# First layer's adjacency product as three fp32r passes, its input split into halves on GpSimd

### What does this kernel compute?

```python
def _L0_gnn_ref(x, W1, W2, b):            # W1 = W2 = adj, so C - A is b alone
    A = jnp.einsum('od,bdn->bon', W1, x)
    C = jnp.einsum('od,bdn->bon', W2, x) + b[None, :, None]
    pre = A[:, :, None, :] + (C - A)[:, :, :, None]
    return jnp.max(jax.nn.relu(pre), axis=-1)
...
x = _layernorm(x + _L0_gnn_ref(x, adj, adj, L0_gnn_b), axis=-1)
x = _layernorm(x + _L1_gnn_ref(x, adj, L1_gnn_weight, L1_gnn_bias), axis=-1)
x = _layernorm(x + _L2_gnn_ref(...), axis=-1)     # attention masked by adj, 8 heads of 32
x = _layernorm(x + _L3_gnn_ref(...), axis=-1)     # attention with an additive mask
```

### What was edited?

The adjacency matrix, transposed, is split once at the start: its upper half by a copy on ScalarE, its lower half by a subtraction on VectorE. In each turn, GpSimd splits the loaded x0 (128x512) by two new instructions: a multiplication by a tile of ones that writes the upper half as fp32r, and, after it, a subtraction that writes the lower half. They stand on GpSimd between the normalisation of unit 0 of attention "a" and `power("n0")`. TensorE's single fp32 matmul becomes three fp32r matmuls of 128x512 into the same bank, which wait for the split instead of the load. The halves of x0 have buffers of their own, two deep.

```diff
+        x0h = halves("x0h", [P, 2, PAIR, D])
+        adjTh = halves("adjTh", [P, N])
...
                 wait_bank(pe, "A0", i, rep)
-                pe.wait_ge(x_loaded[p], (i - p) * 8 + 16)
-                pe.matmul(bank("A0")[:, :], adjT[:, :], x0[:, p, :, :],
-                          start=True, stop=True).then_inc(done["A0"], 1)
+                if rep == 0:
+                    pe.wait_ge(s_adjTh, 2)
+                pe.wait_ge(x0_split, i + 1)
+                for part, (w, x) in enumerate(((0, 0), (1, 0), (0, 1))):
+                    last = pe.matmul(bank("A0")[:, :], adjTh[w][:, :], x0h[x][:, p, :, :],
+                                     start=(part == 0), stop=(part == 2))
+                last.then_inc(done["A0"], 1)
...
+            act.wait_ge(s_adjTc, 1)
+            act.copy(adjTh[0][:, :], adjT[:, :]).then_inc(s_adjTh, 1)
             split_weights(0, 1)
...
+            dve.wait_ge(s_adjTh, 1)
+            dve.wait_ge(s_adjTc, 1)
+            dve.tensor_tensor(adjTh[1][:, :], adjT[:, :], adjTh[0][:, :].bitcast(F32),
+                              ALU.subtract).then_inc(s_adjTh, 1)
...
+            def split_x0(i, rep):
+
+                if not runs("L0", rep):
+                    return
+                p = rep % 2
+                pool.wait_ge(x_loaded[p], (i - p) * 8 + 16)
+                if rep >= 2:
+                    pool.wait_ge(done["A0"], i - 1)
+                pool.tensor_tensor(x0h[0][:, p, :, :].rearrange("p b (c n) -> p (b c) n", n=P),
+                                   x0[:, p, :, :].rearrange("p b (c n) -> p (b c) n", n=P),
+                                   ones[:, :].unsqueeze(1).to_broadcast([P, PAIR * DC, P]), ALU.mult).then_inc(x0u_made, 1)
+                pool.wait_ge(x0u_made, i + 1)
+                pool.tensor_tensor(x0h[1][:, p, :, :], x0[:, p, :, :], x0h[0][:, p, :, :].bitcast(F32),
+                                   ALU.subtract).then_inc(x0_split, 1)
...
                 normalise("a", 0, "a_tail", i, rep)
+                split_x0(i, rep)
                 power("n0", "L0", i, rep)
                 add_bo(i, rep)
                 power("no", "a_out", i, rep)
                 normalise("a", 1, "a_tail", i, rep)
...
+            pool.wait_ge(s_ones, 1)
             engine_program(pool, body)
```

More of the change, by code:

```diff
@@ L164, in gnn_stack_kernel @@
         s_adjTc = sem("adjT_copied")
+        s_adjTh = sem("adjT_halves")
+        x0u_made = sem("x0_upper")
+        x0_split = sem("x0_split")
         s_bvwo = sem("bvwo_done")
```

### What does the profiler show before the change?

One profiled execution on the slowest core, in us unless ns is written; L12 is line 12 of the kernel. 1 busy time (PEld: TensorE's weight loads), 2 busy tenths in 40 slices (PEclk: granted clock), 3 DMA queues, 4 the chain that ended last, 5 costly groups with the idle time before them and its releaser, 6 DMA issues.

```text
span 1714.2 us, 57474 instructions
## 1 busy us (share of the span) xinstructions
PE 1629.8 (95%) x18309; PEld 1435.0 (84%) x18309; DVE 1474.7 (86%) x7635; ACT 1453.7 (85%) x5448; POOL 1128.6 (66%) x1350
## 2 busy tenths in 40 slices
PE   5899999999999999999999999999999999999975
PEld 4688888888888888888888888888888888888864
DVE  5688899898899899889889889989889989988863
ACT  3698988988988988888888898898898898888864
POOL 2567667667667667766766766766766766776552
PEclk9899999999999999999999999999999999999986
DMA  3000000000000000000000000000000000000000
GB/s 103 14 9 26 26 18 18 24 18 18 24 21 15 24 24 12 24 24 12 24 24 12 24 24 18 18 24 18 18 24 22 15 24 24 12 24 13 8 14 19
DMA packets 38636, 37.20 MB, mean 22 GB/s; under 512 B 3264, under 2 KB 38336, under 8 KB 38592
## 3 DMA queue, kind: packets, MB, share of 16 engines
q1 hardware_dynamic: 38592, 36.65, 6.9%
HBM read 19.86 MB, written 16.78 MB: 21 GB/s over the span
## 4 chain that ended last, share of the span: by engine, by line
PE 24%; POOL 24%; issue 20%; ACT 17%; DVE 12%; POOLq 1%; SPq 1%; DMA 0%; DVEq 0%; ACTq 0%
POOL E_c_sb L975 11%; ACT E_c_sb L600 10%; PE S L384 6%; ACT pT_sb L613 4%; PE PT L430 4%; PE GB L370 4%; PE S L370 3%; DVE nt_c_sb L770 3%; PE GB L384 3%; PE S L410 3%; PE GB L448 2%; POOL rstd_nc L992 2%; POOL x1b L980 2%; POOL x2b L980 2%; POOL ox L1046 2%
## 5 line engine op out<-in xcount | busy, mean ns | idle before, releaser
L600 ACT ACTIVATE E_c_sb<-nt_c_sb,nmax_c 128x128 f32<-128x128 f32 x1024 | 397.3, 396 | 4.0 <-DVE nmax_c L770 4.0
L600 ACT ACTIVATE E_a_sb<-nt_a_sb,nmax_a 128x128 f32<-128x128 f32 x1024 | 397.6, 400 | 1.2 <-DVE nmax_a L770 1.2
L975 POOL TENSOR_TENSOR E_c_sb<-E_c_sb,rinv_c 128x1024 f32<-128x1024 f32 x128 | 242.9, 1898 | 219.0 <-DVE rinv_c L781 219.0
L613 ACT COPY pT_sb<-PT 128x512 f32<-128x512 f32 x512 | 287.8, 589 | 72.6 <-PE PT L430 72.5
L975 POOL TENSOR_TENSOR E_a_sb<-E_a_sb,rinv_a 128x1024 f32<-128x1024 f32 x128 | 242.9, 1897 | 91.2 <-DVE rinv_a L781 91.2
L770 DVE CUSTOM_DVE_ANT_0 nt_c_sb<-S,bias_c 128x128 f32<-128x128 f32 x1024 | 226.0, 286 | 9.4 <-issue 8.1
L770 DVE CUSTOM_DVE_ANT_0 nt_a_sb<-S,bias_a 128x128 f32<-128x128 f32 x1024 | 226.1, 287 | 6.8 <-issue 3.6
L600 ACT ACTIVATION_READ_ACCUMULATOR E_a_sb<-nt_a_sb,nmax_a 128x1 f32 x1024 | 203.2, 198 | 0.0
L600 ACT ACTIVATION_READ_ACCUMULATOR E_c_sb<-nt_c_sb,nmax_c 128x1 f32 x1024 | 199.0, 194 | 0.0
L430 PE MATMUL PT<-ident,E_a_sb 128*128 128x128 f32 x1024 | 165.4, 285 | 3.5 <-POOL E_a_sb L975 3.5
L430 PEld LDWEIGHTS PT<-ident,E_a_sb 128*128 128x128 f32 x1024 | 112.0, 142 | 64.2 <-POOL E_a_sb L975 48.7
(11 more groups left out here) (148 smaller groups left out, 5184.2 us busy)
## 6 DMA issues: line engine op xcount, KB each, us to landing
x<-in_x_dram SPq DMA_DIRECT2D x64, 256.0 KB, 2.7
out_dram<-out_sb SPq DMA_DIRECT2D x64, 256.0 KB, 2.2
nt_a_sb<-in_L_gnn_w_qkv_dram SPq DMA_DIRECT2D x1, 768.0 KB, 6.3
nt_c_sb<-in_L_gnn_weight_dram SPq DMA_DIRECT2D x1, 256.0 KB, 3.1
nt_c_sb<-in_L_gnn_w_proj_dram SPq DMA_DIRECT2D x1, 256.0 KB, 6.8
nt_c_sb<-in_L_gnn_Wq_dram SPq DMA_DIRECT2D x1, 256.0 KB, 7.1
nt_c_sb<-in_L_gnn_Wk_dram SPq DMA_DIRECT2D x1, 256.0 KB, 7.3
E_c_sb<-in_L_gnn_Wv_dram SPq DMA_DIRECT2D x1, 256.0 KB, 7.0
```

Source lines behind the costliest of these rows:

```text
L600: last = act.activation(E[L][:, u, h, :], nt[L][:, u, h, :], ACT.Exp, scale=-1.0, bias=nmax[L][:, u, h:h + 1], accum_out=esum[L][:, u, h:h ...
L613: act.copy(pT[u][b][:, :, :], PT[b][:, :, :]).then_inc(pT_copied[L][b], 1)
L975: pool.tensor_tensor(E[L][:, u, :, :], E[L][:, u, :, :], rinv[L][:, u, :].unsqueeze(2).to_broadcast([P, UNIT_HEADS, N]), ALU.mult).then_in ...
```

### How fast was the old version?

| | before |
|---|---|
| time, median of 3 runs | 1711.78 us (1711.52 to 1714.37) |
| the profiled execution's own time | 1715.99 us |
| its span | 1714.2 us |
| mean granted TensorE clock | 0.984 |
| busy: TensorE / VectorE / ScalarE / GpSimd | 95% / 86% / 85% / 66% |
| first layer's product (L494), busy | 68.3 us |
| normalisation of E_a on GpSimd (L975), busy, mean of one | 242.9 us, 1897 ns |

### What did the forecast say?

TensorE is busy 95%, but the turn hangs as much on GpSimd's second normalisation of attention "a"; 61 turns x 2.45 = 149 us plus some 3 at the start, 1712 + 152 = 1864 us, range 1825 to 1885.

### What happened to the run time?

Run time went up by 15.8%.

The kernel after takes 1984.32 us (median of 4 runs, 1977.89 to 1987.98), before 1712.8 us beside it: ratio 1.1581, 95% interval 1.1547 to 1.1614, so about 271 us slower.

The account below looks back on a forecast made before the run.

Parts of the forecast that it names:

- Which chain sets the turn: GpSimd's second normalisation of attention "a" ends at 808.12, TensorE's transposes start at 808.17: slack about nothing.
- The price of the two instructions: Two added GpSimd instructions over 128x512, each 1.29 us like the existing addition, with hand-over about 2.6 us per turn.
- How much of it comes back per turn: The loop closes over GpSimd's delay, nearly all returns each turn: 61 x 2.45 = 149 us, plus some 3 at the start.
- TensorE's pace after the wait: Behind the second unit's transposes TensorE runs about nine microseconds without a gap to the scores; no slower clock was forecast.
- What the three passes save: On TensorE 0.82 us replace 0.89 us, 4 us in all, but this only lengthens the wait for E_a.

### Why was the prediction wrong?

It forecast slower and named the right chain, but 1864 us where 1984.32 were measured, above its range of 1825 to 1885. The missing 120 us are TensorE's clock: it falls to its lower level behind the new wait in nearly every turn, and with that wait filled with useless matmuls the clock stays up and the kernel takes 1860.8 us.

- **Which chain sets the turn: right.** The prediction said that GpSimd's normalisation of the second unit of attention "a" ends just when TensorE needs it for that unit's transposes, so that time inserted ahead of it is lost. After the change TensorE idles 161.0 us there instead of 3.5 us, 2.6 us in each turn of the middle. With the two GpSimd instructions alone, and the product in fp32 as before, the kernel took 1954.6 us beside 1714.4.
- **The price of the two instructions: right.** Forecast 1.29 us each, measured 1.30 and 1.29 us.
- **How much of it comes back per turn: right, a little high.** Forecast 61 turns of 2.45 us and 3 us at the start, 152 us in all. With the stall filled by nine extra matmul passes, which leaves GpSimd's delay as it is and keeps the clock at 0.986, the kernel took 1860.8 us beside 1714.4: 146 us. The turn grew from 25.44 us (801.21 to 826.65) to 27.69 us (876.19 to 903.88), by 2.25: 2.59 us are added ahead of the transposes (6.96 to 9.55 us), and 0.34 us are won back behind them (18.48 to 18.14 us). So a turn lost 0.2 us less than forecast. The total came as near as it did in part because this kernel also lost 12.0 us by the start of the 59 repeating turns (100.79 against 88.80 us), where the forecast has 7.9 us; the changed kernel lost 7.7 us by then (96.49 us).
- **TensorE's pace after the wait: the step that failed.** The prediction took the matmuls behind the stall at their old durations. In the changed kernel, the granted clock falls to its lower level, 1.2 GHz, behind the stall of 2.6 us in 56 of the 59 repeating turns: pairs of 256-column passes start every 0.43 us instead of 0.24 us for some microseconds. From the transposes to the next turn's normalisation it takes 19.64 or 20.95 us, with a mean clock of 0.91 or 0.85, where 18.14 us suffice at full clock. That is 1.5 to 2.8 us per turn. The three turns of the same trace in which the clock stayed up behind the same stall took 27.7 us each, the 56 others 29.15 to 30.63 us. Over the run it is the difference between the stall left open and the stall filled, 1984.3 against 1860.8 us: 124 us. So of the 271 us some 146 are GpSimd's delay and some 125 the clock. Why the clock stayed up in three turns is open.
- **It is the idle time that costs the clock, not the new product.** The kernel whose product is three passes but which splits only in its first two turns took 1714.9 us beside 1714.4 at a clock of 0.984. The one with the old product and a stall of 2.45 us has 0.919 and took 1954.6 us, 30 us less than with the new product; six of its turns kept the full clock instead of three, and no run tells whether the product has a part in that. And with one GpSimd instruction instead of two, TensorE's stall is 1.28 us, the clock stays at 0.988 and the kernel took 1767.9 us: half the inserted time, a fifth of the loss. The loss is therefore not proportional to the delay.
- **What the three passes save: right that it is nothing.** The forecast was 0.82 us against 0.89 us, off the path. The kernel with the three passes alone is at a ratio of 0.9997 (0.9988 to 1.0007): its transposes start at 807.75, right behind the end of GpSimd's normalisation at 807.70.

"TensorE: Matmul & The Clock Gate" of the Trainium skill, section "HAM oscillation — how this bites in real kernels", describes a loop in which a wait in each iteration throttles the clock again, so that each iteration begins its next work at half rate. The traces agree in 56 of 59 turns: one wait of 2.6 us per turn, and a granted clock of 0.91 and 0.85 in the two stretches behind it that were measured.

### What carries over to other kernels?

A new wait on a TensorE that was busy 95% of the time can have two prices: its own length, once per turn if the loop closes over it, and the matmuls behind it at half clock. Here a wait of 1.28 us per turn had the first price alone, and waits of 2.45 and 2.62 us had both. When the trace puts a wait of microseconds in front of dense matmul work, forecast both, and look at the granted clock first when TensorE's busy time grows at equal work. Before giving work to GpSimd because it is idle a third of the time, find the place in its list: the same 1.3 us cost 53 us ahead of a result that TensorE was waiting for and 4 us in a gap.

### What did the runs show of the hardware that was not expected?

- Useless work can pay: nine extra passes of 128x512 in each turn, 2.2 us of TensorE (882.18 to 884.35), took 124 us off the kernel with the stall (1984.3 to 1860.8 us), as the clock went from 0.911 to 0.986.
- GpSimd can hold VectorE up. With the two GpSimd instructions moved behind the second layer's rsqrt, VectorE's fp32 tensor_scalar of 128x256 from SBUF to SBUF took 1302 ns (median) beside them and 403 to 411 ns elsewhere, and the kernel took 1812.5 us beside 1715.3. With one instruction, started only after that tensor_scalar, it was 411 ns and 1718.6 us beside 1714.7. "SBUF — State Buffer" of the Trainium skill, section "SBUF: two separate sides", says that VectorE in a two-port mode and GpSimd take a shared pair of ports by an exclusive lock, held for the whole instruction. The trace agrees as far as it goes: VectorE's two instructions ended at 858.97 us, 0.16 us behind GpSimd's two (858.81 us), and took as long as these did, 1.30 us each beside 1.29 us. That this tensor_scalar runs in a two-port mode is not shown by a run here.
